# Gates of a vision tower as full-height products of stacked parts, with a rearranged start

## The edit

- A gate tile is two products of 128 rows. `h1s` holds the rounded half of `h1` on one half of the partitions and its rest on the other, so high by high and high by low are one product, and the low weights meet both parts in a second one. Tile 8 keeps its three products.
- `h1` is written by three activations instead of two; VectorE makes the low half of the stack; ScalarE copies `h1_hi` for tile 8.
- The rounding of image rows (`split_rows`) moves from VectorE to ScalarE, the rotation table and the output weights from VectorE to GpSimd.
- Loads that put one weight twice in memory, or two taps in one transfer, are split; small constants move from ScalarE's queue to SyncE's; the sine comes ahead of the roundings, and VectorE rounds the convolution's weights.
- TensorE multiplies ones 36 times before the constants have arrived.
- The orders of all four compute engines change in all three phases (only TensorE's steady one is shown).

```diff
-                def gate_pair(k):
-                    if valid(a):
-                        if k == 0:
-                            after(pe, h1lo_ready, a)
-                        o = free_pair(it, q, k)
-                        for n, (w, x) in enumerate(((w_gate_hi, h1_hi), (w_gate_lo, h1_hi), (w_gate_hi, h1_lo))):
-                            for par, rows in enumerate(halves):
-                                ins = mm(o[par], w[rows, k + par, :], x[rows, r, :], n == 0, n == 2)
...
+                def gate_product(k):
...
+                    o = free_bank(it, q, k)
+                    if k < 8:
+                        mm(o, w_gate_hi[:, k, :], h1s[:, r, k % 2, :], True, False)
+                        ins = mm(o, w_gate_lo[:, k, :], h1s[:, r, k % 2, :], False, True)
+                    else:
+                        after(pe, h1lo_ready, a)
+                        mm(o, w_gate_hi[:, 8, :], h1_hi[:], True, False)
+                        mm(o, w_gate_lo[:, 8, :], h1_hi[:], False, False)
+                        ins = mm(o, w_gate_hi[:, 8, :], h1_lo[:], False, True)
+                    ins.then_inc(s_done, 1)
...
+            def idle_products(n):
+                for _ in range(n):
+                    nc.tensor.matmul(bank[0][:, TOK:512], onesq[:], onesq[:, 0:512 - TOK], start=True, stop=True,
+                                     skip_group_check=True)
+            pe.wait_ge(pads_zeroed, FILLS)
+            idle_products(36)
...
# ScalarE, conv_out
-                        nc.scalar.activation(h1_hi[:, q, :], bank[B_FY][:, 0:TOK], ACT.Relu, bias=b1col[:, 0:1])\
-                            .then_inc(h1r_ready, 1)
+                        for par in range(2):
+                            nc.scalar.activation(h1s[halves[par], q, par, :], bank[B_FY][halves[par], 0:TOK], ACT.Relu,
+                                                 bias=b1col[halves[par], 0:1]).then_inc(h1hi_ready, 1)
                         nc.scalar.activation(h1[:, q, :], bank[B_FY][:, 0:TOK], ACT.Relu, bias=b1col[:, 0:1])\
                             .then_inc(h1_ready, 1)
+                def conv_out_high():
...
+                        nc.scalar.copy(h1_hi[:], h1[:, q, :]).then_inc(h1r_ready, 1)
# VectorE
+                def conv_out_low():
+                    if valid(c):
+                        after(dve, h1_ready, c)
+                        for par in range(2):
+                            after(dve, h1hi_ready, c, 2, par + 1)
+                            V.tensor_tensor(h1s[other[par], q, par, :], h1[halves[par], q, :],
+                                            h1s[halves[par], q, par, :].bitcast(F32), ALU.subtract).then_inc(h1s_ready, 1)
...
-            def recurrence_tables():
-                chunk_input_weights()
-                output_weights()
-                rotation_table()
-            between = {1: recurrence_tables, 2: batch_norm_factors}
+            between = {1: chunk_input_weights, 2: batch_norm_factors}
# TensorE, steady order
-                    gate_pair(0)
-                    gate_pair(2)
                     logits()
+                    gate_product(0)
+                    gate_product(1)
+                    output_turn()
+                    gate_product(2)
+                    gate_product(3)
                     first_turn()
-                    output_turn()
-                    gate_pair(4)
-                    gate_pair(6)
+                    gate_product(4)
+                    gate_product(5)
                     conv_taps()
-                    gate_last()
+                    gate_product(6)
+                    gate_product(7)
+                    gate_product(8)
                     conv_outer()
...
+                    own_tokens()
+                    states_to_output()
                     mix_product(6)
                     mix_product(7)
-                    own_tokens()
-                    states_to_output()
+                    weights_turn()
                     l1_pair(0)
                     l1_pair(2)
-                    weights_turn()
+                    weights_spread()
                     second_turn()
-                    mix_product(8)
-                    weights_spread()
                     l2_pair(0)
                     l1_pair(4)
                     first_turn_back()
+                    mix_product(8)
                     l2_pair(2)
```

More of the change, by code:

```diff
@@ L267, in build @@
         ct_turned = sem("ct_turned")
+        pool_chain = sem("pool_chain")
+        rot_ready = sem("rot_ready")
+        out_weights = sem("out_weights")
         ct_ready = sem("ct_ready")
@@ L284, in build @@
         conv_done = sem("conv_done")
+        h1hi_ready = sem("h1hi_ready")
+        h1s_ready = sem("h1s_ready")
         h1_ready = sem("h1_ready")
@@ L368, in gate_input @@
             return shifted[:, k - 6] if k < 8 else outer
-        loads = {"consts": 1, "gate": 2, "bias": 4, "conv": 8, "mix": 0, "logs": 3, "ssm": 0, "ffn": 0}
+        loads = {"consts": 1, "gate": 4, "bias": 4, "conv": 10, "mix": 0, "logs": 3, "ssm": 0, "ffn": 0}
         def twice(src, axis=0):
@@ L421, in _ @@
             ld("ssm", d_raw[:, 1, :], d["L0_attn_D"])
+            sp.dma_start(consts[:], d["consts"]).then_inc(consts_in, 16)
+            for hf in halves:
+                sp.dma_start(b1col[hf], d["L0_tok_b1"].rearrange("(c k) -> c k", k=1)).then_inc(bias_in, 16)
+                sp.dma_start(b3col[hf], d["L0_tok_b3"].rearrange("(c k) -> c k", k=1)).then_inc(bias_in, 16)
             load_x(1, 1)
@@ L425, in _ @@
             for par, ki in ((0, 0), (1, 2)):
-                ld("mix", w_mixA[:, 6 + par], w3v[:, ki, 0:2].rearrange("c kj n -> kj c n"))
+                for kj, hf in enumerate(halves):
+                    ld("mix", w_mixA[hf, 6 + par], w3v[:, ki, kj])
                 ld("mix", w_mixB[other[par], halves[par]], w3v[:, ki, 2])
@@ L490, in _, with settled, rotation_table @@
                 .then_inc(conv_low, 1)
+            steps = [0]
+            def settled(ins):
+                steps[0] += 1
+                ins.then_inc(pool_chain, 1)
+                pool.wait_ge(pool_chain, steps[0])
+            def rotation_table():
+                pool.wait_ge(g_ready, 1)
+                P = nc.gpsimd
+                for m in range(3, 8):
+                    s, n = [stepper[:, c, m - 1:m] for c in range(3)], 1 << (m - 3)
+                    w = min(n, CH + 1 - n)
+                    new, x = rot[:, :, 1 + n:1 + n + w], rot[:, :, 1:1 + w]
+                    P.tensor_scalar(new, x, s[0], None, ALU.mult)
+                    P.tensor_scalar(cross[:, 0, 0:w], x[:, 1], s[2], None, ALU.mult)
+                    ins = P.tensor_scalar(cross[:, 1, 0:w], x[:, 0], s[1], None, ALU.mult)
+                    if m < 7:
+                        P.tensor_scalar(stepper[:, :, m:m + 1], stepper[:, :, m - 1:m], s[0], None, ALU.mult)
+                        for c, x, si in ((0, 1, s[2]), (1, 0, s[1]), (2, 0, s[2])):
+                            ins = P.tensor_scalar(cross[:, c, 16:17], stepper[:, x, m - 1:m], si, None, ALU.mult)
+                    settled(ins)
+                    ins = P.tensor_tensor(new, new, cross[:, 0:2, 0:w], ALU.add)
+                    if m < 7:
+                        ins = P.tensor_tensor(stepper[:, :, m:m + 1], stepper[:, :, m:m + 1], cross[:, :, 16:17], ALU.add)
+                    if m == 3:
+                        P.tensor_copy(rot[:, 0, 0:1], stepper[:, 0, 2:3])
+                        ins = P.tensor_copy(rot[:, 1, 0:1], stepper[:, 2, 2:3])
+                    settled(ins)
+                P.tensor_scalar(nturn[:], rot[:, 1, CH + 1:CH + 2], -1.0, None, ALU.mult).then_inc(rot_ready, 1)
@@ new lines, in output_weights @@
+            def output_weights():
+                pool.wait_ge(g_ready, 1)
+                pool.wait_ge(ct_ready, 1)
+                P = nc.gpsimd
+                for t in range(T):
+                    P.tensor_scalar(w_st[:, :, t, :], ct[:, 0:2, :], lam[:, 0, t + 1:t + 2], None, ALU.mult)
+                    for cc, x in ((0, 2), (1, 0)):
+                        ins = P.tensor_scalar(st_cross[:, cc, t, :], ct[:, x, :], lam[:, 2, t + 1:t + 2], None, ALU.mult)
+                settled(ins)
+                P.tensor_tensor(w_st[:], w_st[:], st_cross, ALU.add).then_inc(out_weights, 1)
@@ L568, in conv_out_low, with rotation_table_once, output_weights_once @@
                     if valid(c):
-                        after(pool, h1_ready, c)
                         after(pool, h1r_ready, c)
-                        nc.gpsimd.tensor_tensor(h1_lo[:, q, :], h1[:, q, :], h1_hi[:, q, :].bitcast(F32), ALU.subtract)\
-                            .then_inc(h1lo_ready, 1)
+                        nc.gpsimd.tensor_tensor(h1_lo[:], h1[:, q, :], h1_hi[:].bitcast(F32), ALU.subtract).then_inc(h1lo_ready, 1)
+                def rotation_table_once():
+                    if isinstance(it, int) and it == 1:
+                        rotation_table()
```

(93 more changed lines are left out.)

211 lines of the change are left out of this document (98 added, 113 removed).

## The computation

```python
t = unfold3x3(x)                                   # [B, HW, 576]
h1 = relu(einsum('bld,dc->blc', t, W1) + b1)       # 64 channels
s = sigmoid(einsum('blc,cd->bld', h1, W2) + b2)    # 576 gates
h = einsum('bld,dc->blc', t * s, W3) + b3
h = h + recurrence(layernorm(h))
h = h + experts(layernorm(h))
```

## Where the time went without the edit

| | |
|---|---|
| median of three runs | 885.04 us (884.15 to 887.21) |
| the profiled execution | 885.35 us, span 883.5 us |
| TensorE (PE) busy | 832.5 us, 94% of the span |
| VectorE (DVE) busy | 672.1 us, 76% |
| ScalarE (ACT) busy | 449.6 us, 51% |
| GpSimd (POOL) busy | 362.0 us, 41% |
| chain that ended last | PE 87%, DVE 6%, issue 3% |
| granted TensorE clock, mean | 0.988 of full speed |

### One profiled run, no edit

How to read it: one execution, slowest core, us unless ns; L and a number is a source line. 1 busy time by engine, 2 the same in 40 slices (tenths; PEclk the granted TensorE clock), 3 DMA queues, 4 the chain that set the end, 5 groups by cost and what they waited for, 6 DMA issues and landing times.

```text
span 883.5 us, 20413 instructions
## 1 busy us (share of the span) xinstructions
PE 832.5 (94%) x6593; PEld 497.8 (56%) x6593; DVE 672.1 (76%) x1503; ACT 449.6 (51%) x866; POOL 362.0 (41%) x346
## 2 busy tenths in 40 slices
PE   0879899999999999999999999999999999999986
PEld 0645555656566556655665566656655665555542
DVE  3688777788778877787778778877797779778873
ACT  1644455555555546454645464646464645455432
POOL 2445544444434443434343434343434343532320
PEclk9889999999999999999999999999999999999999
DMA  6401112201221122102210222022202220100000
GB/s 121 89 10 41 39 38 53 53 20 33 52 52 21 30 52 52 29 22 52 52 33 19 52 52 41 11 52 52 44 8 52 52 51 8 47 12 12 12 13 21
DMA packets 131237, 34.22 MB, mean 39 GB/s; under 512 B 124378, under 2 KB 131074, under 8 KB 131202
## 3 DMA queue, kind: packets, MB, share of 16 engines
q1 hardware_dynamic: 129054, 33.32, 17.4%
q10 hardware_dynamic: 2148, 0.45, 0.3%
HBM read 27.33 MB, written 6.42 MB: 38 GB/s over the span
## 4 chain that ended last, share of the span: by engine, by line
PE 87%; DVE 6%; issue 3%; POOL 1%; ACT 1%; DMA 1%; ACTq 1%; DVEq 0%; POOLq 0%
PE bank L1354 78%; PE bank L1466 3%; PE bank L1474 3%; PE bank L1493 2%; DMA w_convC<-in_L_tok_W_dram 1%; POOL rstd L530 1%; PE bank L1525 1%; ACT gate L687 0%; DVE z L1008 0%; DVE z L1196 0%; DVE w_st L980 0%; DVE gated L1092 0%; DVE z L1178 0%; DVE g_in L959 0%; ACTq L617 0%
## 5 line engine op out<-in xcount | busy, mean ns | idle before, releaser
L687 ACT ACTIVATE gate<-bank,b2col 128x448 f32<-128x448 f32 x252 | 147.0, 635 | 163.1 <-PE bank L1354 149.9
L1354 PE MATMUL bank<-z,w_l 64*64 64x448 f32 (+1 forms) x1344 | 198.4, 552 | 8.1 <-issue 4.5
L741 ACT ACTIVATE z<-bank,c1col 128x448 f32<-128x448 f32 x224 | 130.4, 634 | 148.1 <-PE bank L1354 147.9
L1178 DVE SCALAR_TENSOR_TENSOR z<-bank,nc2col,wbs 128x448 f32<-128x448 f32 x224 | 143.8, 678 | 27.3 <-PE bank L1354 25.3
L1354 PEld LDWEIGHTS bank<-z,w_l 64*64 64x64 f32 (+1 forms) x1344 | 64.2, 133 | 89.7 <-issue 69.4
L1354 PE MATMUL bank<-xn,w_l 64*64 64x448 f32 x896 | 102.9, 544 | 0.2 <-issue 0.2
L1092 DVE SCALAR_TENSOR_TENSOR gated<-gate,xa 128x448 f32<-128x448 f32 x162 | 96.3, 625 | 3.2 <-ACT gate L687 2.8
L1155 DVE TENSOR_TENSOR h<-bank,h 128x448 f32<-128x448 f32 x28 | 17.5, 625 | 100.1 <-PE bank L1354 100.1
L1354 PE MATMUL bank<-gated,w_mixA 128*64 128x448 f32 x448 | 89.9, 540 | 0.0
L571 POOL TENSOR_TENSOR h_lo<-h,h_hi 128x448 fp32r<-128x448 f32 x28 | 37.7, 1347 | 120.5 <-ACT h L727 120.5
L543 POOL TENSOR_TENSOR h2c<-h,csts 128x448 f32<-128x448 f32 x28 | 31.9, 1140 | 120.5 <-ACT csts L712 120.5
(11 more groups left out here) (226 smaller groups left out, 1598.9 us busy)
## 6 DMA issues: line engine op xcount, KB each, us to landing
out_dram<-ostage SPq DMA_DIRECT2D x56, 112.0 KB
xa<-in_x_dram SPq DMA_DIRECT2D x54, 112.0 KB, 2.9
xc<-in_x_dram SPq DMA_DIRECT2D x52, 112.0 KB, 2.8
xc<-in_x_dram SPq DMA_DIRECT2D x52, 110.0 KB, 2.8
xb<-in_x_dram SPq DMA_DIRECT2D x52, 110.0 KB, 2.7
z<-in_x_dram SPq DMA_DIRECT2D x4, 112.0 KB, 2.9
z<-in_x_dram SPq DMA_DIRECT2D x4, 110.0 KB, 3.0
w2raw<-in_L_tok_W_dram SPq DMA_DIRECT2D x1, 288.0 KB
```

Source lines behind the costliest of these rows:

```text
L687: nc.scalar.activation(gate[:, k % 4, :], g, ACT.Tanh, bias=b2col[:, k:k + 1], scale=0.5)\
L741: nc.scalar.activation(z1[:, k, :], g, ACT.Relu, bias=c1col[:, k // 2:k // 2 + 1])\
L1178: V.scalar_tensor_tensor(z2[:, k, :].rearrange("p (b x) -> p b x", b=NB), g.rearrange("p (b x) -> p b x", b=NB), nc2col[:, k % 2, k // 2:k ...
L1354: return nc.tensor.matmul(dst, lhsT, rhs, start=start, stop=stop, skip_group_check=True)
```

## A guess before measuring

The prediction took TensorE to bound the steady part. Stacked gates were to add about 21 us and start and tail to return about 14 us: 885 + 21 - 14 = 892 us, range 873 to 904.

## Timing with the edit

Change in run time: +0.8%.

The kernel takes 893.33 us (median of five runs, 890.87 to 893.79); before, over five runs on the same chip, 885.20 us. The ratio is 1.008 (95% interval 1.0059 to 1.0102): slower by 0.8%. The time forecast was 892 us.

A forecast was written before the change was run, and what follows sets the result against it.

The forecast's parts named there:

- The steady part is bound by TensorE: Steady iterations: TensorE sets the time, waiting only 2.9 us in all from 200 to 800 us; some 24 of 28 iterations.
- Stacking needs four steps where pairs needed three: Gates, steady iterations: four more steps per iteration, 0.82 us, plus about 0.1 us for more groups; about +21 us.
- The other additions cost nothing: Two more activations and the row split on ScalarE, the stack's lower half on VectorE: priced at zero.
- Moving tables and row rounding off VectorE ends the wait of iteration 2: Start, iteration 2: most of TensorE's 5.54 us wait and the slow products after it go; about 7 us saved.
- Shorter waits in the tail give 2 us: Tail of the kernel: shorter waits save 2 us.
- The idle products end long before the first convolution and do nothing: Start: TensorE's idle products end long before the first convolution, so they were given no effect.
- Loads and roundings bring the first convolution forward by about 5 us: Start: VectorE rounds the weights, the sine comes ahead, smaller loads may land sooner; about 5 us saved.
- The strongest way to the other side: Start gains 28 us, new orders save some 0.3 us per iteration: 871 us; faster by over 0.3% had chance 0.28.

## Looking back

### Why the time was forecast and the mechanism was not

**The main cause of the outcome is the table of output weights, moved to GpSimd and reached late there.** With that table alone back on VectorE the kernel took 885.56 us instead of 893.33, which is level with the 885.5 us of the kernel before on the same chip: the whole loss. VectorE makes the table in 4.4 us (51.19 to 55.57 us), in a stretch of iteration 1 where the changed kernel leaves it idle for 7.62 us; GpSimd takes 13.4 us (80.6 to 94.0 us), in order, in front of the sums of states that TensorE multiplies next. Those sums were begun at 93.97 us instead of 81.94 us, the convolution of iteration 4 came 8.9 us later (113.5 against 104.6 us) and that of iteration 6 still 8.7 us later (173.1 against 164.4 us). The late start of GpSimd's queue is the other half: leaving out the products of ones, with the table still on GpSimd, also took the loss away (885.88 us). The chain that ended last goes through the same place:

```profile
90.94 1.72 POOL z L544 x2
...
92.75 1.26 POOL w_st L546
94.01 0.61 POOL xst L620
...
95.29 3.25 PE bank L1409 x32
```

From the convolution of iteration 3 to that of 4 the changed kernel takes 28.6 us, and 20.5 us with the table back on VectorE. Of these 8.1 us, 3.3 are the wait for the sums and 1.7 the longer wait that follows for `xnt`. The other 3.1 us are slow products behind these two waits: the granted clock was 0.54 of full speed from 95.2 to 98.6 us and 0.53 from 108.4 to 111.7 us, mostly at the lower of TensorE's two levels, and 1.00 for the same work with the table back. TensorE's timeline, first of the changed kernel, then with the table back:

```profile
95.29 3.22 PE L1409 MATMUL bank<-xst,w_st 128*64 128x112 f32 x32 [3.15 <-POOL xst L621]
...
108.39 0.82 PE L1535 MATMUL bank<-consts,xnt 112*128 112x112 f32 x4 [3.12 <-DVE xnt L1132]
```

```profile
91.20 1.70 PE L1421 MATMUL bank<-xst,w_st 128*64 128x112 f32 x32
...
101.11 0.57 PE L1547 MATMUL bank<-consts,xnt 112*128 112x112 f32 x4 [1.44 <-DVE xnt L1142]
```

Point by point, as the prediction put it:

- *The steady part is bound by TensorE.* Right. TensorE waits for nothing from 200 to 800 us in the new kernel either.
- *Stacking needs four steps where pairs needed three, 0.82 us more per iteration, with 0.1 us for more groups about +21 us over 24 iterations* (24 times 0.92 us are 22.1). Wrong. The iteration went from 29.17 to 28.98 us, a gain of 3.7 us from iteration 6 to 25. The count of steps was right: gate products, summed from start to start over their blocks in one iteration of the timeline, took 3.54 us before and 4.27 us after, 0.73 us more. What failed is the step from there to the iteration. Its cost was taken from products alone, and the seams, the changes from one kind of product to the next, got a flat +0.1 us, where they gave time back. With half-height gates put back into the new orders an iteration took 29.40 us, 0.42 us longer than stacked, although it has four steps fewer: the step before a seam between half-height and full-height products takes about 0.1 us more, and so does the step after it, and four transposes between two half-height pairs take 0.63 us instead of 0.35 us. The Trainium skill, "TensorEngine Tiling (Array Packing)", section "Key Properties", says that a change of tiling mode drains TensorE; the trace agrees, with these 0.1 us. The kernel before had its pairs two in a row, with fewer seams; the new orders break the gates up with transposes, where every half-height pair pays both seams. So the gain needs both parts: the new orders with half-height gates are 0.23 us per iteration slower than the kernel before (29.40 against 29.17), and stacking takes 0.42 us off that. One stretch got shorter by the orders alone: the last one of the experts, 32 records of TensorE, took 5.12 us before and 4.72 us after, and 4.72 us too with half-height gates in the new orders.
- *The other additions cost nothing, as ScalarE and VectorE have room.* Right in the steady part, where ScalarE's busy time over the kernel rose by 37.7 us and VectorE's by 39.3 us without a wait of TensorE.
- *Moving tables and row rounding off VectorE ends the wait of iteration 2, 7 us of the 14 that start and tail were to give.* Wrong in its sign: the start as a whole lost 11.2 us. What left VectorE was priced, and what arrived on GpSimd was not, although the wait in question, 5.54 us before the convolution of iteration 2, was one for GpSimd already. A wait of 7.31 us for GpSimd, which makes the rotation table, took its place. With both tables back on VectorE, behind its other work of iteration 1, the convolution of iteration 2 did come 5 us earlier than before the change (54.5 against 59.4 us), but that of iteration 4 1.0 us later, and the kernel took 885.09 us.
- *Shorter waits in the tail give 2 us.* Wrong: from the convolution of iteration 25 to the end it took 0.7 us more (168.05 against 167.34 us).
- *The idle products end long before the first convolution and do nothing.* Wrong. The 36 products of ones took 15.62 us, until 22.4 us, with the last input of the convolution ready at 15.8 us. Without them the kernel took 885.88 us. This loss is not a second one: without them and with the tables back it took 886.30 us, so the gains don't add. Holding the first convolution cost time because all of GpSimd's later work, the output weights too, began later: without the products of ones GpSimd had both tables done 4.9 and 6.3 us earlier.
- *Loads and roundings bring the first convolution forward by about 5 us.* Right in kind: without the products of ones it came 8.5 us earlier than before the change (15.97 against 24.45 us), with them 1.1 us. None of it reached the end: in the four kernels that had the output weights back on VectorE, or no products of ones, or both, the convolution of iteration 6 came at 164.4 to 165.3 us, against 161.9 us before the change.
- *The strongest way to the other side: the start gains 28 us, and the new orders take 0.3 us per iteration out of the changes between products.* Half of it came true, and by more: gates took 0.73 us more, the iteration 0.20 us less, so orders and stacking together took 0.93 us out of the rest. The start gained nothing.

So the total, 892 forecast and 893.33 measured, came from two errors of opposite sign, about 25 us each: -3.7 us instead of +21 for the steady part, and +11.9 us instead of -14 for start and tail (11.2 and 0.7). The sum was right by chance.

What stays open: why those four kernels all reach iteration 6 some 3 us later than the kernel before. Their convolutions of iteration 2 lie between 52.3 and 60.2 us, those of iteration 4 between 104.6 and 105.5 us, so something holds iteration 4 there that the runs don't name. Half-height gates in the new orders, with both tables on GpSimd, end up in the same place (105.4 us, and 164.7 us for iteration 6): there GpSimd reached the output weights 3.3 us earlier than with stacked gates. The last two filling iterations, from the convolution of 4 to that of 6, take 29.9 us each, where they took 29.0 us before, which makes 1.7 us of it; with half-height gates in the new orders they take 59.4 us together against 58.1, so most of it comes without stacking. Nor do the runs tell what each engine's order gives. TensorE's old steady order beside the new ones of the other engines took 1002.75 us, with 3.7 us of waits for VectorE and ScalarE per iteration.

### What to carry to other kernels

Price work that moves to another engine by that engine's own durations, and by what stands behind it in that engine's queue: 13.4 us on GpSimd against 4.4 us on VectorE, ahead of the operation that TensorE needed, decided the loss here. Add to a wait of TensorE the slow products behind it: 3.1 us beside 5.0 us of waits in the step where the loss arose. Count TensorE's products together with their neighbours, since a product that is shorter by one step but of another tile height can cost more than it saves (29.40 against 28.98 us per iteration). A forecast of several large terms should be compared with the trace term by term, even when the sum is right.

### What the hardware showed that was not expected

- One GpSimd operation of one shape took 0.60, 1.52 or 3.15 us (the 128x128 `w_st` rows above). The 3.15 us one began at 85.76 us, and from 86.29 to 88.52 us VectorE ran four gating operations with both inputs in SBUF; the 1.52 us one at 80.58 us fell on VectorE's scan, whose inputs are both in SBUF too. The 0.60 us one at 83.57 us ran while VectorE read one of its two inputs from PSUM. It goes the other way too: VectorE's 128x2 operations took 1.00 to 1.11 us each at 12.6 to 15.8 us, while GpSimd split weights and rows, and 0.17 us at 17.6 us, when it had ended. The Trainium skill, "SBUF — State Buffer", section "Who interferes with whom", says that a VectorE instruction with two SBUF inputs contends with a GpSimd instruction that reads SBUF; the trace agrees in the first case.

```profile
12.60 1.00 DVE L949 TENSOR_SCALAR small<-small 128x2 f32<-128x2 f32 x1
13.63 1.11 DVE L950 TENSOR_SCALAR small<-small 128x2 f32<-128x2 f32 x1
...
17.64 0.17 DVE L957 TENSOR_SCALAR small<-small 128x2 f32<-128x2 f32 x1
```

- GpSimd operations on a single column were not free: the 128x1 `cross` at 39.54 us took 0.28 us, a copy of one column at 41.25 us 0.18 us. The rotation table has 43 small operations, none over 26 columns: 15 us from 37.8 to 52.8 us.
- 15.62 us of products of ones did not give TensorE its fast pace. Behind them the steps of the first convolution were still 0.37 us and fell to 0.21 us only at 26.7 us. Without them the fast pace was there by the end of the first convolution, which had begun at 15.46 us: its outer products at 20.11 us took 0.97 us, as they do at 27.18 us behind the products of ones, against 1.57 us at the slow pace of the kernel before (28.69 us). Then TensorE stood 6.16 us for VectorE and came back slow: from 27.25 to 36.9 us the granted clock was 0.50, the lower of its two levels. So the gates of iteration 1 were slow there behind that wait, which the products of ones had covered. TensorE's timeline without the products of ones:

```profile
20.11 0.97 PE L1409 MATMUL bank<-xc,w_convC 128*64 128x448 f32 x4
27.25 1.09 PE L1409 MATMUL bank<-ct,g_in 128*128 128x64 f32 x4 [6.16 <-DVE ct L1039]
```
